# Seven PSUM banks for the first layer, and one group of small matmuls a round in the banks of slots 3 to 6

## The chip, the cores and the metric

The kernel runs on one core of a Trainium2 chip. The metric is device time in microseconds, the median of the runs shown. The program is one block in which each of the five engines has its own list of instructions, executed in order; they meet only at semaphores.

## The reference, cut to what matters

The input is 16 images. Each becomes 1024 tokens of 64 channels, and these run through one block:

```
h = patches @ W.T + b + pos_embed                                 # embed, 64 -> 64
h = h + attn(layernorm(h))    # 8 heads of 8: k, v = per-head layernorms; out = q @ (k.T @ v)/1024, + q
u = layernorm(h)
logits = u @ gate_w + gate_b                                      # 16 experts, the best 2 with softmax weights
moe = sum over the 2 of weight * (relu(u @ w1[e] + b1[e]) @ w2[e] + b2[e])
h = h + layernorm(u + moe) * gamma + beta
```

All is float32. The kernel computes all 16 experts for every token and weights them (zero for 14 of them). That is 16 chunks of 128 hidden units for each of two tiles of 512 tokens.

## The kernel before, in words

**Batches in a pipeline.** One batch is one image. A loop over steps `s` from -3 to 18 is written out on every engine; in step `s` the experts of batch `s` are computed, while batches `s + 1`, `s + 2` and `s + 3` go through gating, attention and embedding, and `s - 1` to `s - 3` through the last layernorm and the store. Everything up to the step numbers is fixed in the source.

**Rounds and slots.** A step has four rounds. In a round TensorE computes eight first-layer products of 128 hidden units by 512 tokens (`hidden`, L936), one a *slot* (slot 0 to 7); even slots are tile 0 and use the upper 64 rows of the array, odd ones tile 1 and the lower 64, so two neighbours run side by side. Slots 1, 3 and 5 go to ScalarE for the ReLU (L527) and then to GpSimd for the gate (L388); slots 0, 2, 4, 6 and 7 go to VectorE, which does both in one instruction (L744). The gated slots lie in SBUF, and the second layer (`combine`, L947, with two bias matmuls a step, L954) takes them one round later and sums them in the bank `py`. A float32 matmul stands as two rows in the trace, so a round's first layer is one group "x16" of L936, and its second layer one of L947.

**Banks.** PSUM has eight banks of 512 float32 a partition. Five (`ps0` to `ps4`) are a ring for the slots: a slot waits until the slot five places earlier has been read, slot 5 for slot 0, 6 for 1, 7 for 2. One is `py`. Two, `pm` and `pa`, serve all small matmuls: embedding (`embed_patches`, L860), the transposes (`turn_tokens` L869, `turn_x` L903, `turn_gates` L922, `tokens_again` L963), the gate's logits (L909), and the attention matrix (`gram` L876, `times_v` L882, `times_k` L887, `attention` L894).

**The order on TensorE.** In each round: the first layer, a group of small matmuls, the second layer of the round before, and in rounds 0 and 1 a further group of small ones: `turn_x` | `gate_logits`, `gram`; `turn_tokens`, `times_v` | `times_k`, `embed_patches`; `tokens_again`, `attention`; `turn_gates` twice.

**The order on VectorE.** In each round first what reads `pm` and `pa`, then five slots, then work that needs only SBUF: the heads' sums, means and squares (L589 to L618), the scales (L626 to L642), the two best experts (L701 to L726), the statistics for the second layernorm (L674, L682). One batch's embedding is read by `add_position` (L585), its attention matrix by `attention_matrix` and `add_identity` (L654, L662), its attention by `scale_attention` (L667).

**GpSimd** gates its three slots a round, and adds the attention to `h` (L330), centres the tokens (L324), adds beta and the residual, and computes the two experts' softmax (L335 to L356).

Of the kernel before, what the change touches and what calls it, by code (L numbers as in the profile page):

```python
# [53 lines left out]
SRING = 5  # L54
# [27 lines left out]
def tower(nc, patches, tok_w, pos, vectors, kv_weight, kv_bias, per_row, w1, w2, b2, fixed, out):  # L82
    with ExitStack() as ctx:
# [107 lines left out]
        ps = [ctx.enter_context(nc.psum_tensor(f"ps{i}", [P, W], F32)) for i in range(SRING)]  # L191
        py = ctx.enter_context(nc.psum_tensor("py", [P, W], F32))
        pa = ctx.enter_context(nc.psum_tensor("pa", [P, W], F32))
        pm = ctx.enter_context(nc.psum_tensor("pm", [P, W], F32))
# [42 lines left out]
        def wait(eng, s, value):  # L237

            if value > 0:
                eng.wait_ge(s, value)  # L240

# [66 lines left out]
        def _(pool):  # L308
# [18 lines left out]
            def add_attention(k, par):  # L327
                pool.wait_ge(osc_ready, k + 1)
                wait(pool, hb_ready, k)
                nc.gpsimd.tensor_tensor(h2[:, :], osc[:, :], h[par][:, :], ALU.add).then_inc(h2_ready, 1)  # L330
# [60 lines left out]
            def gate_burst(s, par, r):  # L391
                for n in POOL_SLOTS:
                    gate_chunk(s, par, r * BURST + n)
                    if r == 3 and n == POOL_SLOTS[0] and has(s + 2):
                        shift_again(s + 2)

            def step(s, par):
                for r in range(ROUNDS):
                    if has(s):
                        gate_burst(s, par, r)  # L400
                    elif r == 3 and has(s + 2):
                        shift_again(s + 2)
# [7 lines left out]
                    if r == 2 and has(s + 2):  # L410
                        add_attention(s + 2, par)
                    if r == 2 and has(s + 1):
                        weigh_experts(s + 1)
                    if r == 3 and has(s + 3):
                        center_tokens(s + 3, 1 - par)
# [6 lines left out]
        def _(act):  # L422
# [26 lines left out]
            def copy_ht(k):  # L449
                act.wait_ge(ht_turned, k + 1)  # L450
                wait(act, attended, k)
                nc.scalar.activation(ht[:, :], pm[:, :], ACT.Copy).then_inc(ht_copied, 1)

            def copy_t(k):
                act.wait_ge(t_done, k + 1)
                nc.scalar.activation(tm[:, :], pa[0:C + 1, 128:128 + C], ACT.Copy).then_inc(t_copied, 1)
# [19 lines left out]
            def copy_x(k, par):  # L476
# [3 lines left out]
                nc.scalar.activation(xs[par][:, :], pm[:, :], ACT.Copy).then_inc(xs_ready, 1)  # L480
# [8 lines left out]
            def copy_gates(k, par, half):  # L489
                act.wait_ge(g_turned, 2 * k + half + 1)  # L490
                wait(act, y_pairs, CHUNKS * (k - 1))
                nc.scalar.activation(gt[par][:, half * W:(half + 1) * W], (pm, pa)[half][:, :],
# [28 lines left out]
            def relu(s, q):  # L521
# [5 lines left out]
                nc.scalar.activation(rl[n % RRING][:, :], ps[g % SRING][:, :], ACT.Relu,  # L527
# [6 lines left out]
            def step(s, par):  # L534
                for r in range(ROUNDS):
                    if r == 3 and has(s + 2):
                        root_again(s + 2)
                    if has(s):
                        relu_burst(s, r)
                    if r == 0 and has(s + 2):  # L540
                        roots(s + 2)
                    if r == 0 and has(s + 1):
                        copy_x(s + 1, 1 - par)
                    if r == 0 and has(s - 1):
                        copy_y(s - 1)
                    if r == 1 and has(s + 2):
                        copy_t(s + 2)
                        copy_ht(s + 2)
                    if r == 1 and has(s - 2):
                        square_last(s - 2)  # L550
                        root_last(s - 2)
                        scale_last(s - 2)
                    if r == 2 and has(s + 3):
                        square_heads(s + 3)
                    if r == 2 and has(s + 1):
                        spread_gates(s + 1)
                    if r == 3 and has(s + 2):
                        normalise_again(s + 2)
# [3 lines left out]
                    if r == 3 and has(s + 3):  # L562
                        square_tokens(s + 3)
# [4 lines left out]
        def _(dve):  # L568
# [13 lines left out]
            def add_position(k, par):  # L582
                dve.wait_ge(embedded, k + 1)
                wait(dve, h2_ready, k - 1)
                nc.vector.tensor_tensor(h[par][:, :], pm[:, :], posb[:, :], ALU.add).then_inc(h_ready, 1)  # L585
# [62 lines left out]
            def copy_m(k):  # L648
                dve.wait_ge(m_done, k + 1)
                nc.vector.tensor_copy(maug[:, :], pa[0:C + 1, 0:C + 1]).then_inc(m_copied, 1)  # L650

            def attention_matrix(k):
                dve.wait_ge(kv_done, k + 1)
                nc.vector.tensor_tensor(am0[:, :].rearrange("p (n c) -> p n c", n=2),  # L654
                                        pa[:, 256:256 + C].unsqueeze(1).to_broadcast([P, 2, C]),
# [8 lines left out]
            def scale_attention(k, par):  # L664
                dve.wait_ge(attended, k + 1)
                wait(dve, h2_ready, k)
                nc.vector.tensor_tensor(blocks(osc), blocks(pa), per_block(rstd1[par]),  # L667
# [25 lines left out]
            def add_gate_bias(k):  # L693
                dve.wait_ge(logits_done, k + 1)
                nc.vector.tensor_tensor(experts(logit), pm[:, 0:T * NE].rearrange("p (t e) -> p t e", e=NE),
# [39 lines left out]
            def gate_chunk(s, par, q):  # L735
# [8 lines left out]
                nc.vector.scalar_tensor_tensor(hg[g % GRING][:, :], ps[g % SRING][:, :], nb1[:, c:c + 1],  # L744
# [35 lines left out]
            def add_ffn(k):  # L780
# [3 lines left out]
                nc.vector.tensor_tensor(yc[:, :], pm[:, :], xn[k % 3][:, :], ALU.add).then_inc(yc_ready, 1)  # L784
# [5 lines left out]
            def gate_burst(s, par, r):  # L790
                for n in range(BURST):
                    if n not in POOL_SLOTS:
                        gate_chunk(s, par, r * BURST + n)
                    if r == 3 and n == 2 and has(s + 2):
                        scale_again(s + 2)

            def step(s, par):
                for r in range(ROUNDS):
                    if r == 1 and has(s + 2):
                        copy_m(s + 2)  # L800
                    if r == 1 and has(s + 1):
                        add_gate_bias(s + 1)
                    if r == 2 and has(s + 2):
                        attention_matrix(s + 2)
                        add_identity(s + 2)
                    if r == 2 and has(s + 3):
                        add_position(s + 3, 1 - par)
                    if r == 3 and has(s - 1):
                        add_ffn(s - 1)
                    if has(s):  # L810
                        gate_burst(s, par, r)
                    elif r == 3 and has(s + 2):
                        scale_again(s + 2)
                    if r == 0 and has(s + 2):
                        token_scale(s + 2, par)
                        head_denominators(s + 2)
                        invert_heads(s + 2)
                        normalise_heads(s + 2)
                    if r == 0 and s == -2:
                        kv_diagonals()  # L820
                    if r == 1 and has(s + 1):
                        top_values(s + 1)
                        top_gap(s + 1)
                        top_places(s + 1)
                        places_as_floats(s + 1)
                        mark_experts(s + 1)
                    if r == 1 and has(s - 2):
                        invert_last(s - 2)
                    if r == 1 and s == -1:
                        out_bias()  # L830
                    if r == 2 and has(s + 2):
                        scale_attention(s + 2, par)
                    if r == 2 and has(s + 1):
                        first_weight(s + 1)
                    if r == 2 and has(s + 3):
# [4 lines left out]
                    if r == 2 and s == -2:  # L840
                        centre_out_weights()
                    if r == 2 and has(s + 2):
# [3 lines left out]
                    if r == 3 and has(s + 3):  # L846
                        head_squares(s + 3)
                        token_squares(s + 3)
# [6 lines left out]

# [205 lines left out]
```

## Time and profile before

| | us |
|---|---|
| median of 3 runs (lowest, highest) | 678.01 (676.53, 678.45) |
| the profiled execution | 675.29 |
| its span, first to last instruction | 673.1 |
| TensorE busy in the span | 621.1 (92%) |
| VectorE busy | 447.0 (66%) |
| GpSimd busy | 403.5 (60%) |
| ScalarE busy | 333.1 (49%) |

A row of the timeline gives the start in microseconds from the span's first instruction, the time from the start of the first to the end of the last instruction merged in it, engine, line and operation, output and inputs with their shapes, and the count; in brackets the idle time of the engine before it and what ended it. A matmul's end is modelled and lies beyond the start of the next one, so lengths of groups on TensorE are best taken from one group's start to the next one's start. The granted TensorE clock was at its half level (0.5) up to some 60 us and at full level (1.0) from there to 660 us.

### The profile page before, as it was taken

The page shows a single profiled execution, that of the slowest core. Times are in us where ns is not written, and L with a number is a line of the kernel's source. Part 1 is how long each engine was busy: PE and PEld are TensorE (multiplying, and loading weights), DVE is VectorE, ACT ScalarE, POOL GpSimd, SP SyncE. Part 2 cuts the span into 40 slices and gives each one's busy share as a digit, 9 for nine tenths or more (in the row PEclk, how much of TensorE's full clock was granted, in tenths as well). Part 3 has the DMA queues.
Part 4 walks back from the last instruction along what each step waited for, and adds up shares of the span by engine and source line. Part 5 has one row for each costly group of instructions (what it writes and reads, how often), then busy time and mean ns, then how long its engine had stood idle before and what let it go on. Part 6 is the DMA issues. An engine that isn't in the chain of part 4 may idle for free.

```text
span 673.1 us, 10705 instructions
## 1 busy us (share of the span) xinstructions
PE 621.1 (92%) x3136; PEld 306.5 (46%) x3136; DVE 447.0 (66%) x1373; ACT 333.1 (49%) x930; POOL 403.5 (60%) x397
## 2 busy tenths in 40 slices
PE   1357999999999999999999999999999999999990
PEld 1254545445544545445444545454444544444440
DVE  3576876768686776778586776778587676664440
ACT  1205263555455565555456564545556555544525
POOL 2224664656657675776667575765667576675553
PEclk9757999999999999999999999999999999999996
DMA  5000000000100001010100001010000000000000
GB/s 174 16 16 1 18 1 16 1 1 0 32 1 33 0 1 33 0 32 2 32 1 24 10 0 33 1 33 0 32 1 6 12 1 18 0 17 1 16 17 31
DMA packets 5867, 11.21 MB, mean 17 GB/s; under 512 B 1041, under 2 KB 1330, under 8 KB 5682
## 3 DMA queue, kind: packets, MB, share of 16 engines
q1 hardware_dynamic: 5426, 10.24, 4.7%
q8 instruction: 26, 0.43, 0.3%
q10 hardware_dynamic: 288, 0.25, 0.1%
q14 instruction: 31, 0.25, 0.1%
q0 software_dynamic: 96, 0.04, 0.0%
HBM read 6.33 MB, written 4.19 MB: 16 GB/s over the span
## 4 chain that ended last, share of the span: by engine, by line
PE 87%; issue 3%; POOL 1%; DVE 0%; POOLq 0%; ACT 0%
PE ps L936 37%; PE py L947 33%; PE pm L909 2%; PE pa L876 2%; PE py L954 2%; PE pa L894 2%; PE pm L860 2%; PE pm L922 1%; PE pm L963 1%; PE pm L869 1%; PE pm L903 1%; PE pa L922 1%; PE pa L887 1%; POOL yg L374 1%; POOL hg L388 0%
## 5 line engine op out<-in xcount | busy, mean ns | idle before, releaser
L388 POOL TENSOR_TENSOR hg<-rl,gt 128x512 f32<-128x512 f32 x192 | 240.1, 1276 | 199.1 <-ACT rl L527 199.1
L744 DVE SCALAR_TENSOR_TENSOR hg<-ps,nb,gt 128x512 f32<-128x512 f32 x320 | 232.4, 746 | 68.5 <-PE ps L936 51.2
L936 PE MATMUL ps<-xs,w1f 64*128 64x512 f32 x1024 | 259.6, 613 | 0.0
L947 PE MATMUL py<-hg,w2s 128*64 128x512 f32 x1024 | 236.3, 598 | 0.0
L527 ACT ACTIVATE rl<-ps,b1s 128x512 f32<-128x512 f32 x192 | 130.4, 686 | 136.8 <-PE ps L936 136.6
L936 PEld LDWEIGHTS ps<-xs,w1f 64*128 64x128 f32 x1024 | 124.6, 187 | 112.6 <-issue 101.6
L947 PEld LDWEIGHTS py<-hg,w2s 128*64 128x64 f32 x1024 | 67.9, 136 | 121.0 <-issue 111.1
L432 ACT ACTIVATE sq<-hc 128x512 f32<-128x512 f32 x16 | 10.1, 632 | 81.7 <-DVE hc L606 81.7
L472 ACT ACTIVATE xn<-h,shift,rstd 128x64 f32<-128x64 f32 x128 | 44.3, 434 | 1.1 <-POOL shift L362 1.1
L618 DVE TENSOR_REDUCE ss<-sqt 128x8 f32<-128x512 f32 x16 | 11.0, 686 | 41.5 <-ACT sqt L437 41.5
L517 ACT ACTIVATE yn<-yc,rstd 128x64 f32<-128x64 f32 x128 | 32.5, 337 | 7.3 <-DVE rstd L788 7.3
L498 ACT ACTIVATE yt<-py 128x512 f32<-128x512 f32 x16 | 9.6, 598 | 52.9 <-PE py L947 52.9
L330 POOL TENSOR_TENSOR h<-osc,h 128x512 f32<-128x512 f32 x16 | 20.4, 1276 | 23.7 <-DVE osc L667 23.5
L335 POOL TENSOR_TENSOR egap<-fixed_sb,gap 128x8 f32<-128x8 f32 x16 | 26.4, 1649 | 13.3 <-DVE gap L707 13.3
L503 ACT ACTIVATE sq<-yc 128x64 f32<-128x64 f32 x128 | 30.8, 248 | 0.9 <-DVE yc L784 0.9
L650 DVE COPY maug<-pa 65x65 f32<-65x65 f32 x16 | 3.6, 222 | 40.1 <-PE pa L876 40.1
L876 PE MATMUL pa<-naug 128*65 128x65 f32 x256 | 20.0, 236 | 7.9 <-DVE naug L642 7.9
L374 POOL TENSOR_TENSOR yg<-yn,vectors_sb 128x512 f32<-128x512 f32 x16 | 20.5, 1279 | 10.9 <-ACT yn L517 10.9
L860 PE MATMUL pm<-wt,xin 128*128 128x128 f32 x128 | 19.7, 301 | 6.8 <-DMA wt<-in_tok_w 6.7
L485 ACT ACTIVATE spread<-gates 128x1024 f32<-128x1024 f32 x16 | 17.0, 1060 | 16.3 <-POOL gates L356 16.3
L503 ACT ACTIVATION_READ_ACCUMULATOR sq<-yc 128x1 f32 x128 | 24.8, 194 | 0.0
L368 POOL TENSOR_TENSOR hb<-h,vectors_sb 128x512 f32<-128x512 f32 x16 | 23.2, 1449 | 1.7
(98 smaller groups left out, 640.1 us busy)
## 6 DMA issues: line engine op xcount, KB each, us to landing
xin<-in_patches SPq DMA_DIRECT2D x16, 256.0 KB, 2.6
out<-res SPq DMA_DIRECT2D x16, 256.0 KB, 2.0
w1f<-in_w SPq DMA_DIRECT2D x1, 1024.0 KB, 5.0
w2f<-in_w SPq DMA_DIRECT2D x1, 512.0 KB, 5.8
posb<-in_pos SPq DMA_DIRECT2D x1, 256.0 KB, 3.8
fixed_sb<-in_fixed ACTq DMA_DIRECT2D x1, 140.0 KB
vectors_sb<-in_vectors ACTq DMA_DIRECT2D x1, 104.0 KB, 4.4
wt<-in_tok_w POOLq DMA_DIRECT2D x2, 16.0 KB, 4.6
```

The lines of the kernel that those rows point to most:

```text
L335: nc.gpsimd.tensor_tensor(egap[:, :], euler[:, :], gap[:, :], ALU.pow).then_inc(egap_ready, 1)
L374: nc.gpsimd.tensor_tensor(blocks(yg), blocks(yn), over_blocks(gam), ALU.mult).then_inc(yg_ready, 1)
L388: nc.gpsimd.tensor_tensor(hg[g % GRING][:, :], rl[n % RRING][:, :], gt[par][:, tile_of(q)], ALU.mult).then_inc(gated_pool, 1)
L472: last = nc.scalar.activation(xn[k % 3][:, block_of(t)], h2[:, block_of(t)], ACT.Identity, bias=shift2[:, t:t + 1], scale=rstd2[:, t:t + 1])
L503: last = nc.scalar.activation(sq3[:, block_of(t)], yc[:, block_of(t)], ACT.Square, accum_out=ss3[:, t:t + 1])
L517: last = nc.scalar.activation(yn[:, block_of(t)], yc[:, block_of(t)], ACT.Copy, scale=rstd3[:, t:t + 1])
L527: nc.scalar.activation(rl[n % RRING][:, :], ps[g % SRING][:, :], ACT.Relu, bias=b1s[:, c:c + 1]).then_inc(relu_done, 1)
L744: nc.vector.scalar_tensor_tensor(hg[g % GRING][:, :], ps[g % SRING][:, :], nb1[:, c:c + 1], gt[par][:, tile_of(q)], ALU.max, ALU.mult).the ...
L860: last = nc.tensor.matmul(pm[:, j * P:(j + 1) * P], xin[par][:, j * P:(j + 1) * P], wt[:, :], start=True, stop=True)
L876: last = nc.tensor.matmul(pa[0:C + 1, 0:C + 1], naug[:, t, :], naug[:, t, :], start=(t == 0), stop=(t == T - 1))
L936: nc.tensor.matmul(ps[g % SRING][:, :], w1f[rows, c * P:(c + 1) * P], xs[par][rows, :], start=True, stop=True).then_inc(s_done, 1)
L947: last = nc.tensor.matmul(py[tile * C:(tile + 1) * C, :], w2s[:, c * C:(c + 1) * C], hg[(g + tile) % GRING][:, :], start=c == 0, stop=c == ...
```

## The change

The first layer gets seven banks, `ps0` to `ps6`; slot `n` of every round is in bank `n`, and slot 7 in bank 0. `pm` and `pa` are gone: the small matmuls write to `ps3` to `ps6`, between the second layer of one round and the first layer of the next. So slot 7 waits for slot 0 of its own round to be read, slot 0 for slot 7 of the round before, and the slots 1 to 6 for the same slot of the round before; slots 3 to 6 wait also for the reader of the small result that lay in their bank (`small_read`).

On TensorE a round is now first layer, second layer, one group of small matmuls. A batch's `embed_patches` comes one round earlier than before, its `turn_tokens` three and its `gram` one (both now in the step of the embedding), its `attention` one, its `gate_logits` one later. The other engines' lists are rearranged to fit: on VectorE every round begins with the five slots, and all other work follows behind them; the sums and means of a batch move to round 0, its squares to round 1, its scales (`token_scale` to `normalise_heads`) to round 2, all of step `s` for batch `s + 3`. On GpSimd `center_tokens` moves behind the slots of round 0, `add_attention` from round 2 to round 1, `shift_again` from between the slots of round 3 to behind them. On ScalarE the squares, roots and copies move with their producers, and `root_again` and `normalise_again` to the end of round 3. The number and the shapes of all instructions stay as they were.

The core of the diff (left out: the same bank names in the readers, the list of ScalarE, the waits of the remaining small matmuls):

```diff
-SRING = 5
+BANKS = BURST - 1
...
+        def bank_of(g):
+            return g % BURST % BANKS
...
@@ GpSimd @@
             def step(s, par):
                 for r in range(ROUNDS):
                     if has(s):
-                        gate_burst(s, par, r)
-                    elif r == 3 and has(s + 2):
-                        shift_again(s + 2)
+                        for n in POOL_SLOTS:
+                            gate_chunk(s, par, r * BURST + n)
+                    if r == 0 and has(s + 3):
+                        center_tokens(s + 3, 1 - par)
...
+                    if r == 1 and has(s + 2):
+                        add_attention(s + 2, par)
...
@@ VectorE @@
             def step(s, par):
                 for r in range(ROUNDS):
...
+                    if has(s):
+                        for n in range(BURST):
+                            if n not in POOL_SLOTS:
+                                gate_chunk(s, par, r * BURST + n)
+                    if r == 0 and has(s + 2):
                         attention_matrix(s + 2)
                         add_identity(s + 2)
+                    if r == 0 and has(s + 3):
                         add_position(s + 3, 1 - par)
                         head_sums(s + 3, 1 - par)
                         token_sums(s + 3)
                         token_mean(s + 3)
                         center_heads(s + 3, 1 - par)
+                    if r == 1 and has(s + 1):
+                        add_gate_bias(s + 1)
+                    if r == 1 and has(s + 2):
+                        scale_attention(s + 2, par)
+                    if r == 1 and has(s - 2):
+                        invert_last(s - 2)
+                    if r == 1 and has(s + 1):
+                        top_values(s + 1)
+                        top_gap(s + 1)
+                    if r == 1 and has(s + 3):
+                        head_squares(s + 3)
+                        token_squares(s + 3)
...
+                    if r == 2 and has(s + 1):
+                        top_places(s + 1)
+                        places_as_floats(s + 1)
+                        mark_experts(s + 1)
+                        first_weight(s + 1)
+                    if r == 2 and has(s + 3):
+                        token_scale(s + 3, 1 - par)
+                        head_denominators(s + 3)
+                        invert_heads(s + 3)
+                        normalise_heads(s + 3)
...
+                    if r == 3 and has(s + 2):
                         statistics(s + 2, 0)
                         statistics(s + 2, 1)
                         aggregate(s + 2)
+                    if r == 3 and has(s + 3):
+                        copy_m(s + 3)
+                    if r == 3 and has(s - 1):
+                        add_ffn(s - 1)
+                    if r == 3 and has(s + 2):
+                        scale_again(s + 2)
...
@@ TensorE @@
             def hidden(s, par, q):
                 g = STEP * s + q
+                r, n = divmod(q, BURST)
                 c = q // TILES
-                if g >= SRING and on_pool(g - SRING):
-                    pe.wait_ge(relu_done, pool_gated(g - SRING))
-                elif g >= SRING:
-                    pe.wait_ge(gated_dve, dve_gated(g - SRING))
+                if n == BURST - 1:
+                    slot_read(g - n)
+                elif g >= BURST:
+                    slot_read(g - 1 if n == 0 else g - BURST)
+                small_read(s, r, n)
...
             def step(s, par):
                 for r in range(ROUNDS):
                     if has(s):
                         first_layer(s, par, r)
...
                     if r == 0 and has(s - 1):
                         second_layer(s - 1, 1 - par, ROUNDS - 1)
                     elif has(s) and r > 0:
                         second_layer(s, par, r - 1)
+                    if r == 0 and has(s + 2):
+                        times_v(s + 2)
+                    if r == 0 and has(s + 3):
+                        embed_patches(s + 3, 1 - par)
+                    if r == 0 and has(s + 2):
+                        times_k(s + 2)
                     if r == 0 and has(s + 1):
+                        turn_x(s + 1)
+                    if r == 1 and has(s + 1):
                         gate_logits(s + 1, 1 - par)
                     if r == 1 and has(s + 2):
+                        attention(s + 2)
+                    if r == 2 and has(s + 3):
+                        turn_tokens(s + 3)
+                    if r == 3 and has(s + 1):
+                        turn_gates(s + 1, 0)
+                        turn_gates(s + 1, 1)
+                    if r == 3 and has(s + 3):
+                        gram(s + 3)
+                    if r == 3 and has(s - 1):
+                        tokens_again(s - 1)
```

## Rows read from the trace of the kernel before

**Rows 1.** The page's busy times, and the chain that ended last by engine.

```profile
PE 621.1 (92%) x3136; PEld 306.5 (46%) x3136; DVE 447.0 (66%) x1373; ACT 333.1 (49%) x930; POOL 403.5 (60%) x397
...
PE 87%; issue 3%; POOL 1%; DVE 0%; POOLq 0%; ACT 0%
```

**Rows 2.** Stretches from one round 0 to the next: first step, a middle one, 13, 14.

```profile
55.74:93.71 37.97, 36.59 (x177) 18.01 (x176) 26.78 (x84) 18.87 (x40) 22.38 (x22) 0.94 0.02 8
322.71:360.87 38.16, 38.16 (x198) 18.65 (x196) 27.45 (x86) 20.66 (x58) 25.12 (x24) 1.00 0.05 15
551.71:588.56 36.85, 36.85 (x191) 17.73 (x189) 24.11 (x78) 19.61 (x56) 23.58 (x23) 1.00 0.02 8
588.56:622.47 33.91, 33.91 (x159) 14.91 (x157) 18.35 (x52) 15.63 (x42) 21.88 (x21) 1.00 0.02 9
```

**Rows 3.** Timeline of TensorE, from round 3 of one step to round 2.

```profile
313.85 4.32 PE L936 MATMUL ps<-xs,w1f 64*128 64x512 f32 x16
318.10 0.66 PE L922 MATMUL pm<-fixed_sb,spread 128*128 128x128 f32 x4
...
319.13 3.65 PE L947 MATMUL py<-hg,w2s 128*64 128x512 f32 x16
322.71 3.94 PE L936 MATMUL ps<-xs,w1f 64*128 64x512 f32 x16
326.59 0.66 PE L903 MATMUL pm<-fixed_sb,xn 128*128 128x128 f32 x4
327.17 3.65 PE L947 MATMUL py<-hg,w2s 128*64 128x512 f32 x16
...
341.76 0.43 PE L887 MATMUL pa<-tm,kvaug 65*128 65x64 f32 x2
342.04 1.11 PE L860 MATMUL pm<-wt,xin 128*128 128x128 f32 x8
343.08 2.41 PE L936 MATMUL ps<-xs,w1f 64*128 64x512 f32 x9
```

**Rows 4.** Timeline of VectorE: five slots of round 0, and two of round 3.

```profile
323.87 3.98 DVE L744 SCALAR_TENSOR_TENSOR hg<-ps,nb,gt 128x512 f32<-128x512 f32 x5 [0.97 <-PE ps L936]
...
315.40 1.40 DVE L744 SCALAR_TENSOR_TENSOR hg<-ps,nb,gt 128x512 f32<-128x512 f32 x2
```

**Rows 5.** Timeline of VectorE and GpSimd in rounds 1 and 2: small work.

```profile
310.38 0.69 DVE L667 TENSOR_TENSOR osc<-pa,rstd 128x512 f32<-128x512 f32 x1 [0.32 <-PE pa L894]
...
311.09 0.64 DVE L589 TENSOR_REDUCE hsum<-h 128x64 f32<-128x512 f32 x1
311.15 1.28 POOL L330 TENSOR_TENSOR h<-osc,h 128x512 f32<-128x512 f32 x1 [0.53 <-DVE osc L667]
...
311.90 0.58 DVE L595 TENSOR_SCALAR hmean<-hsum 128x64 f32<-128x64 f32 x1
...
312.52 0.68 DVE L606 TENSOR_TENSOR hc<-h,hmean 128x512 f32<-128x512 f32 x1
...
313.13 1.10 DVE L674 BATCH_NORM_STATS2 halves<-h 128x6 f32<-128x64 f32 x8
...
337.80 0.70 DVE L701 MAX8 top<-logit 128x8 f32<-128x16 f32 x8
...
342.24 0.29 DVE L654 TENSOR_TENSOR am<-pa,fixed_sb 128x128 f32<-128x128 f32 x1 [1.51 <-PE pa L887]
342.56 0.29 DVE L662 TENSOR_TENSOR am<-am,fixed_sb 128x128 f32<-128x128 f32 x1
343.18 0.69 DVE L585 TENSOR_TENSOR h<-pm,posb 128x512 f32<-128x512 f32 x1 [0.33 <-PE pm L860]
```

**Rows 6.** Single lines of VectorE: duration in ns, lowest/median/highest, first and last start.

```profile
L595 DVE TENSOR_SCALAR hmean<-hsum x16: 184/578/630, 10.5 to 540.9; 128x64 f32<-128x64 f32 x16
...
L632 DVE SCALAR_TENSOR_TENSOR den<-std,hstd x16: 224/627/631, 14.2 to 556.9; 128x64 f32<-128x64 f32 x16
...
L707 DVE TENSOR_TENSOR gap<-top x16: 172/173/174, 40.0 to 603.4; 128x8 f32<-128x8 f32 x16
```

More of the change, by code:

```diff
@@ L409, in step @@
                         gate_sum(s + 1)
-                    if r == 2 and has(s + 2):
-                        add_attention(s + 2, par)
                     if r == 2 and has(s + 1):
                         weigh_experts(s + 1)
-                    if r == 3 and has(s + 3):
-                        center_tokens(s + 3, 1 - par)
+                    if r == 3 and has(s + 2):
+                        shift_again(s + 2)
                     if r == 3 and has(s - 2):
@@ L552, in step @@
                         scale_last(s - 2)
+                    if r == 1 and has(s + 3):
+                        roots(s + 3)
                     if r == 2 and has(s + 3):
-                        square_heads(s + 3)
+                        copy_ht(s + 3)
                     if r == 2 and has(s + 1):
                         spread_gates(s + 1)
-                    if r == 3 and has(s + 2):
-                        normalise_again(s + 2)
                     if r == 3 and has(s + 1):
@@ L561, in step @@
                         copy_gates(s + 1, 1 - par, 1)
-                    if r == 3 and has(s + 3):
-                        square_tokens(s + 3)
+                    if r == 3 and has(s + 2):
+                        root_again(s + 2)
+                        normalise_again(s + 2)
             pipeline(act, step)
@@ L804, in step @@
+                    if r == 0 and has(s + 2):
                         attention_matrix(s + 2)
                         add_identity(s + 2)
-                    if r == 2 and has(s + 3):
+                    if r == 0 and has(s + 3):
                         add_position(s + 3, 1 - par)
[L808 to L826, printed above, removed]
@@ L854, in _, with slot_read, bank_after_slot @@
             pe.wait_ge(sparse_in, 2 * 16)
+            def slot_read(g):
+                if on_pool(g):
+                    pe.wait_ge(relu_done, pool_gated(g))
+                else:
+                    pe.wait_ge(gated_dve, dve_gated(g))
+            def bank_after_slot(s, r, n):
+                if has(s):
+                    slot_read(STEP * s + r * BURST + n)
             def embed_patches(k, par):
                 pe.wait_ge(loaded, 16 * (k + 1))
-                wait(pe, ht_copied, k)
+                bank_after_slot(k - 3, 0, 5)
+                wait(pe, g_copied, 2 * k - 4)
                 for j in range(TT):
-                    last = nc.tensor.matmul(pm[:, j * P:(j + 1) * P], xin[par][:, j * P:(j + 1) * P],
+                    last = nc.tensor.matmul(ps[5][:, j * P:(j + 1) * P], xin[par][:, j * P:(j + 1) * P],
                                             wt[:, :], start=True, stop=True)
@@ L886, in times_k @@
                 pe.wait_ge(t_copied, k + 1)
-                nc.tensor.matmul(pa[:, 256:256 + C], kaug[:, :], tm[:, :], start=True,
+                bank_after_slot(k - 2, 0, 4)
+                wait(pe, yc_ready, k - 3)
+                nc.tensor.matmul(ps[4][:, 0:C], kaug[:, :], tm[:, :], start=True,
                                  stop=True).then_inc(kv_done, 1)
@@ L914, in turn_gates @@
                 pe.wait_ge(spread_ready, k + 1)
+                bank_after_slot(k - 1, 3, 6 - half)
                 if half == 0:
-                    pe.wait_ge(h_ready, min(k + 3, B))
-                    wait(pe, yc_ready, k - 1)
+                    pe.wait_ge(ht_copied, min(k + 3, B))
                 else:
@@ L935, in hidden @@
                 rows = slice(q % TILES * C, (q % TILES + 1) * C)
-                nc.tensor.matmul(ps[g % SRING][:, :], w1f[rows, c * P:(c + 1) * P], xs[par][rows, :],
+                nc.tensor.matmul(ps[bank_of(g)][:, :], w1f[rows, c * P:(c + 1) * P], xs[par][rows, :],
                                  start=True, stop=True).then_inc(s_done, 1)
@@ L980, in step @@
                         first_layer(s, par, r)
-                    if r == 0 and has(s + 1):
-                        turn_x(s + 1)
-                    if r == 1 and has(s + 2):
-                        turn_tokens(s + 2)
-                        times_v(s + 2)
-                    if r == 2 and has(s - 1):
-                        tokens_again(s - 1)
-                    if r == 2 and has(s + 2):
-                        attention(s + 2)
-                    if r == 3 and has(s + 1):
-                        turn_gates(s + 1, 0)
-                        turn_gates(s + 1, 1)
                     if r == 0 and has(s - 1):
```

154 lines of the change are left out of this document (77 added, 77 removed).

## The prediction

> **What bounds the kernel now.** I read the busy times and the chain first: TensorE is busy 92% of the span and holds 87% of the chain [rows 1]. The windows say what "busy" hides: a middle step lasts 38.16 us and TensorE's rows cover all of it, at full clock, while VectorE is busy 27.45 and GpSimd 25.12 of it [rows 2]. Since modelled ends cover short waits, the loss has to be read from starts. On TensorE's timeline a round's second layer, 16 rows of 512 columns, takes 3.58 from its start to the next group's (319.13 to 322.71). The first layer, 16 rows of 512 columns too, takes 3.88 in round 0 (322.71 to 326.59), as it does in rounds 1 and 2, and 4.25 in round 3 (313.85 to 318.10) [rows 3]. So it waits for its ring: .3 in three rounds, .65 in round 3, 1.55 a step. The waits are for slots 5 and 7, which need slots 0 and 2 of the same round read. VectorE starts slot 0 at 1.16 behind the round's first matmul (322.71 to 323.87) and takes .75 (3.98 for five at the pace of the data; two without waiting take 1.40, so the second starts .65 behind the first) [rows 3, 4]. Everything else on TensorE is matmuls that stay. That is all there is to gain: 1.55 of 38.16.
>
> **What the change does to the sum.** Against the profiled execution of 675.29 us; the median of the runs shown lies 2.7 above it, which I add at the end.
>
> *The groups that stay.* Of 38.16 the first layers take 15.89 (3 x 3.88 + 4.25); second layers and small groups take the other 22.27. Their number and shapes stay, they are only regrouped, and hand-overs between groups of different shape are about .1 each on either side of the comparison. I carry 22.3, with .2 either way.
>
> *The first layer without a wait.* 3.6, from the second layer's 3.58. Slots 1 to 6 now need slots read a round earlier: free. Slot 7 needs slot 0 of its own round, and is due one pair before the end: two passes of .43 and .1 of hand-over, so at 2.65 behind the round's start. Slot 0 is read at 1.16 + .75, and about .05 later (VectorE's own dependent pair, 342.24 + .29 to 342.56, needs .03 [rows 5]) slot 7 may go: 1.96, well before 2.65. In a round in which VectorE is free at 1.16, the ring costs nothing: 3.6, a gain of .28, or of .65 in round 3.
>
> *Where VectorE is not free.* Every round on VectorE now begins with the slots, but the small work *behind* the slots of the round before needs the small matmuls, and these now stand directly in front of the next first layer. So that work runs while the first layer runs, and slot 0 queues behind it. Slot 7 then waits on TensorE, with slot 6 going alone beside it, and the second layer behind it, whose operands are ready, waits too. If slot 7 starts at t, the round's first layer lasts t + 1.05 (its two passes, a restart and the hand-over).
>
> Round 1 (behind round 0's small work). Let T be the start of `times_k`. The next round starts at T + .28 + .58 = T + .86 (341.76 to 342.04; `turn_x` 326.59 to 327.17) [rows 3]. VectorE reads its product at T + .48 (342.24), the identity follows at +.32 (342.56), `add_position` .2 later (a .29 instruction, overlapped by .08), takes .69, and the heads' sums start .03 behind it [rows 5]. From the sums to `center_heads` it takes 1.43 in the row (311.09 to 312.52), but .39 of this is `hmean` at .58 where it can be .18 [rows 5, 6]: it ends just when GpSimd's addition does (311.15 + 1.28 = 312.43). I take 1.04, since GpSimd, behind its slots of round 0, now waits for this very chain. `center_heads` holds VectorE for .61 (312.52 to 313.13) [rows 5]. In all .48 + .32 + .2 + .72 + 1.04 + .61 = 3.37; with the slot's .75 and .05, slot 7 goes at T + 4.17 = 3.3 behind the round's start. First layer: 4.35, in place of 3.88. With GpSimd in the way it would be 4.75; with an idle VectorE 3.6.
>
> Round 2 (behind round 1's). `scale_attention` starts .1 behind the round's start, as `add_position` does (343.08 to 343.18) [rows 3, 5], and takes .69, overlapped by .08: .7. A small reciprocal adds .1, the eight maxima .75 (337.80 on) [rows 5]: 1.55. Then `top_gap`, .17 in every row [rows 6], and the two reductions of squares at about .6 each (as `hsum`, .64). Here GpSimd is in the way: its `add_attention` now starts right behind `scale_attention`, as it did at 310.38 + .69 to 311.15, and runs 1.28 [rows 5], so from .88 to 2.16. No row shows `top_gap` under it. Two rows bound it: `hmean` under this same addition ended with it [rows 5]; and an instruction of VectorE that takes nothing from GpSimd's path, such as the reductions, loses nothing. `den`, with two inputs from SBUF like `top_gap`, takes .22 at best and .63 in the median [rows 6]. I take the nearest, `hmean`: `top_gap` ends with the addition, and the reductions start at 2.15 in place of 1.65. Slot 0 is then read from 3.35 to 4.1, slot 7 goes at 4.15, and the first layer lasts 5.2; without the wait for GpSimd, 4.7.
>
> The Trainium skill has a rule for this (SBUF — State Buffer, "Who interferes with whom"): a VectorE instruction with two SBUF inputs contends with a GpSimd instruction that reads SBUF, the one that comes second blocks for the whole of the other, and `tensor_reduce` never contends on this chip. By it `top_gap` waits and 5.2 holds; were it not so, 4.7. The rows of `hmean` and `den` agree with it.
>
> Round 3 and round 0. Behind round 2's slots VectorE has about 5 us of scales and experts' marks (none of it waits for TensorE); it is through about 1.6 to 1.8 behind round 3's start, and slot 0 then is read by 2.5: just in time for 2.65. In front of round 0 stands only `add_ffn` (.1 + .6) and a reciprocal: through at .8, in time. 3.6 each.
>
> *The sum.* 3.6 + 4.35 + 5.2 + 3.6 = 16.75 in place of 15.89, with .15 for `turn_x` and its like now handing over to a first layer: 39.15 in place of 38.16, +1.0 a step. It counts in steps 1 to 12, in which batches `s + 2` and `s + 3` exist: +12.
>
> Steps 13 to 15 have no new batch to embed. VectorE's chain in front of round 1 falls away, that of round 2 too (from step 14), and what is left is .28 in each of four rounds: -1.1 a step. Batch 15's `gram` and `turn_tokens` are already done before step 13 (1.6 less there: .58 as `turn_x`, and an estimate of 1 from the 1.04 of `embed_patches` [rows 3]), against .4 for `top_gap` and .7 for `times_k`, which now waits for the copy behind `times_v` uncovered. Together -3.8.
>
> The fill: before, the first first-layer matmul starts at 55.74, behind chains of single instructions [rows 2]. The chain of batch 0 stays the same; more of batch 2 lies before it, in the shadow of VectorE's and GpSimd's gating work. In step 0 what `gram` and `gate_logits` cost behind the first round (at half clock, TensorE 36.59 busy of 37.97) is partly already done. I put both together at -1.5, and bound them by +4 and -5. The end (from the last second layer on) is the same chain.
>
> 675.29 + 12 - 3.8 - 1.5 = 682; with 2.7 for the median, 684.7. I say 685.
>
> **The rivals.**
>
> *A, the lock does not touch `top_gap`* (8 elements; its 16 rows never vary [rows 6], but none of them lies under a 1.28 addition). Round 2 is 4.7, the step +.5, steps 1 to 12 +6; sum 676, median 679: no change that can be told. Half of the way to it would come from a `hmean` or a reduction .2 faster in each round.
>
> *B, the ring wins: faster.* Its place is VectorE's queue in front of slot 0 of rounds 1 and 2. Decisive is whether slot 0's read starts before 1.85 (2.65 - .75 - .05) behind the round's start; then all four first layers take 3.6, a step 36.85, which is -1.3 for 12 steps, with -3.8 and -1.5: 654, median 657. If only one of the two rounds gets there, it is about 670. For it: VectorE is idle 10.7 of 38.16 [rows 2], so there is room, if the order left it. Against it: the rows put 3.4 and 2.6 to 3.1 us of VectorE's work behind the last small matmul.
>
> *C, GpSimd gets late as well.* It gates round 0's slots behind ScalarE's ReLUs, which now stand behind `normalise_again`; if a gate (or its 1.28 like) still runs when `hmean` or the identity is due, round 1 costs .4 more, and if round 2's scales are blocked longer, round 3 exceeds its 2.65, by up to .5. Then +1.9 a step, 23 in all: 693, median 695. For it: GpSimd's chain has no slack that I could read to better than half a microsecond in round 3. Against: in round 0 it should be idle .9 us before the identity.
>
> *D, it does not do what it says*: the ring's .28 was not a wait but the cost of the shape, and remains. Then every round is .28 longer than I count: 14 us on top in 12 steps and the tail, about 698. Against: round 3, with VectorE late, is longer by just what VectorE is late.
>
> **How the numbers follow.** Forecast .43; A .17; B .20 (all of it .08, half .12); C .13; D .07. A comparison of this kernel can tell about .3%, 2 us, from no change. The forecast's own range is 681 to 690. B's half lies at 670, C at 695; the range that leaves out the whole of B, D and an outlying part of C is 670 to 696. Slower by over 2 us: the forecast less its lower edge, C, D and a third of A: .66. Same: most of A and a little of the forecast: .15. Faster: B less a little: .19.
>
> **What would show it.** After: the first layer's start-to-start by round 3.6, 4.35, 5.2, 3.6 (round 0 to 3); a step of 39.1; VectorE's first slot of rounds 1 and 2 at about 2.5 and 3.35 behind the round's start, with `hmean` at .18 and `top_gap` at about .65. A `top_gap` of .17 speaks for A; first layers of 3.6 in rounds 1 and 2 for B and would make the prediction wrong in its sign; round 3 over 4 and `hmean` at .58 for C; 3.88 in round 0 for D.

## The result, and the profile after

The changed kernel takes 678.83 us (median of 20 runs), the kernel before in the same comparison 676.50 (20 runs): a ratio of 1.0031, 95% interval 1.0021 to 1.0040. In this comparison it is slower, by 2.3 us between the medians. That is less than the kernel before's own executions differ: 674.78 to 678.75 here, and its medians beside the experiments below are 676.95, 678.25 and 678.46. Forecast were 685 against 678.01, a ratio of 1.010. The sign is right, the size three times too large. The profiled executions are 678.71 and 675.29 us, spans 676.5 and 673.1.

Windows of the kernel after: first step, a middle one, 13 and 14; columns as before (length, then busy time and instructions of PE, PEld, DVE, ACT, POOL, clock, DMA).

```profile
55.76:92.88 37.12, 34.96 (x179) 15.89 (x178) 26.81 (x83) 15.07 (x32) 22.69 (x22) 1.00 0.04 8
325.95:364.79 38.84, 38.47 (x199) 17.12 (x198) 26.70 (x85) 19.80 (x58) 25.11 (x24) 1.00 0.04 15
559.02:593.95 34.93, 34.62 (x171) 14.64 (x170) 23.47 (x72) 17.37 (x51) 23.28 (x23) 1.00 0.02 8
593.95:626.74 32.79, 32.79 (x159) 13.07 (x158) 19.10 (x53) 17.73 (x53) 23.21 (x23) 1.00 0.02 9
```

Against [rows 2]: a middle step is .68 longer (38.84 for 38.16), step 0 .85 shorter, steps 13 and 14 1.9 and 1.1 shorter. The first step begins at the same point (55.76 for 55.74). The 12 middle steps make +8.1, step 0 makes -.8, and what follows from step 13 to the end -3.9: together +3.4, the difference of the spans.

The middle step on TensorE, kernel after (L982 first layer, L993 second):

```profile
325.92 3.70 PE L982 MATMUL ps<-xs,w1f 64*128 64x512 f32 x16
329.55 3.65 PE L993 MATMUL py<-hg,w2s 128*64 128x512 f32 x16
333.14 0.33 PE L896 MATMUL ps<-kvaug,maug 65*65 65x64 f32 x2
...
334.25 0.33 PE L903 MATMUL ps<-tm,kvaug 65*128 65x64 f32 x2
334.42 0.61 PE L921 MATMUL ps<-fixed_sb,xn 128*128 128x128 f32 x4
334.96 4.52 PE L982 MATMUL ps<-xs,w1f 64*128 64x512 f32 x16
339.41 1.08 PE L993 MATMUL py<-hg,w2s 128*64 128x512 f32 x4
...
345.84 3.70 PE L982 MATMUL ps<-xs,w1f 64*128 64x512 f32 x14
349.91 1.12 PE L982 MATMUL ps<-xs,w1f 64*128 64x512 f32 x2 [0.38 <-DVE hg L744]
350.96 3.65 PE L993 MATMUL py<-hg,w2s 128*64 128x512 f32 x16
354.55 0.66 PE L877 MATMUL ps<-fixed_sb,hcen 128*128 128x128 f32 x4
355.13 3.70 PE L982 MATMUL ps<-xs,w1f 64*128 64x512 f32 x16
358.77 3.65 PE L993 MATMUL py<-hg,w2s 128*64 128x512 f32 x16
```

The first layers, from their start to the next group's start, are 3.63, 4.45, 5.12 and 3.64, where the kernel before had 3.88 three times and 4.25 ([rows 3] and the prediction). In round 2 the last two of 16 rows, slot 7, stand apart, with VectorE's slot as what they waited for: this row names the wait. VectorE in front of the rounds 1 and 2, the same step:

```profile
334.62 0.29 DVE L654 TENSOR_TENSOR am<-ps,fixed_sb 128x128 f32<-128x128 f32 x1 [3.56 <-PE ps L903]
...
336.73 0.18 DVE L595 TENSOR_SCALAR hmean<-hsum 128x64 f32<-128x64 f32 x1
...
337.56 3.38 DVE L744 SCALAR_TENSOR_TENSOR hg<-ps,nb,gt 128x512 f32<-128x512 f32 x5
...
345.94 0.69 DVE L667 TENSOR_TENSOR osc<-ps,rstd 128x512 f32<-128x512 f32 x1 [0.68 <-PE ps L912]
...
346.66 0.66 DVE L701 MAX8 top<-logit 128x8 f32<-128x16 f32 x8
347.36 0.65 DVE L707 TENSOR_TENSOR gap<-top 128x8 f32<-128x8 f32 x1
347.93 0.67 DVE L613 TENSOR_REDUCE hss<-sq 128x64 f32<-128x512 f32 x1
...
349.12 3.37 DVE L744 SCALAR_TENSOR_TENSOR hg<-ps,nb,gt 128x512 f32<-128x512 f32 x5
```

Slot 0 is read 2.6 behind the start of round 1 (334.96 to 337.56) and 3.3 behind that of round 2 (345.84 to 349.12), where VectorE could read it at 1.16 [rows 3, 4]; all five slots are then read without a pause (3.38 for 3.98). `hmean` is at .18, `top_gap` at .65. GpSimd's addition at the same time:

```profile
346.71 1.26 POOL L335 TENSOR_TENSOR h<-osc,h 128x512 f32<-128x512 f32 x1 [1.83 <-DVE osc L667]
```

It ends at 347.97, `top_gap` at 348.01, like `hmean` under it in [rows 5].

### The profile page after: what moved, and what is told of

It is laid out like the page before. It is cut to its first block, busy times and chain, and to the rows that moved or that the text cites. A ratio compares the mean times of both kernels' runs of the same rounds, so it can differ in the third digit from the quotient of the medians.

```text
span 676.5 us, 10945 instructions
## 1 busy us (share of the span) xinstructions
PE 623.4 (92%) x3136; PEld 283.1 (42%) x3136; DVE 439.8 (65%) x1373; ACT 320.8 (47%) x930; POOL 403.9 (60%) x397
## 4 chain that ended last, share of the span: by engine, by line
PE 78%; issue 6%; DVE 5%; POOL 1%; ACT 1%; DVEq 0%; POOLq 0%
PE py L993 32%; PE ps L982 30%; PE ps L943 2%; PE ps L930 2%; PE ps L912 2%; PE py L1000 2%; PE ps L866 2%; PE ps L887 2%; DVE hg L744 2%; DVE hss L613 1%; DVE top L701 1%; PE ps L877 1%; PE ps L921 1%; PE ps L1011 1%; POOL yg L379 1%
## 5 line engine op out<-in xcount | busy, mean ns | idle before, releaser
L982 PE MATMUL ps<-xs,w1f 64*128 64x512 f32 x1024 | 262.9, 605 | 5.4 <-DVE hg L744 5.4
L744 DVE SCALAR_TENSOR_TENSOR hg<-ps,nb,gt 128x512 f32<-128x512 f32 x320 | 226.6, 745 | 31.2 <-PE ps L982 19.2
L993 PE MATMUL py<-hg,w2s 128*64 128x512 f32 x1024 | 236.6, 598 | 0.0
L982 PEld LDWEIGHTS ps<-xs,w1f 64*128 64x128 f32 x1024 | 101.4, 186 | 126.8 <-issue 101.1
L993 PEld LDWEIGHTS py<-hg,w2s 128*64 128x64 f32 x1024 | 67.8, 136 | 157.6 <-issue 105.8
L527 ACT ACTIVATE rl<-ps,b1s 128x512 f32<-128x512 f32 x192 | 118.1, 678 | 9.4 <-PE ps L982 9.4
L328 POOL TENSOR_TENSOR hcen<-h,nmean 128x512 f32<-128x512 f32 x16 | 23.1, 1443 | 61.2 <-DVE nmean L601 61.2
L695 DVE TENSOR_TENSOR logit<-ps,vectors_sb 128x128 f32<-128x128 f32 x16 | 4.7, 293 | 61.0 <-PE ps L930 61.0
L492 ACT ACTIVATE gt<-ps 128x512 f32<-128x512 f32 x32 | 17.5, 595 | 53.9 <-PE ps L943 53.9
L654 DVE TENSOR_TENSOR am<-ps,fixed_sb 128x128 f32<-128x128 f32 x16 | 4.7, 292 | 51.5 <-PE ps L903 51.4
L452 ACT ACTIVATE ht<-ps 128x512 f32<-128x512 f32 x16 | 9.5, 593 | 49.8 <-PE ps L877 49.8
L943 PE MATMUL ps<-fixed_sb,spread 128*128 128x128 f32 x128 | 18.4, 289 | 11.4 <-ACT spread L485 11.4
L650 DVE COPY maug<-ps 65x65 f32<-65x65 f32 x16 | 3.6, 223 | 37.4 <-PE ps L887 37.4
```

The costliest lines, as they stand in the source:

```text
L328: nc.gpsimd.tensor_tensor(blocks(hcen), blocks(h[par]), per_block(nmean1), ALU.add).then_inc(hcen_ready, 1)
L527: nc.scalar.activation(rl[n % RRING][:, :], ps[bank_of(g)][:, :], ACT.Relu, bias=b1s[:, c:c + 1]).then_inc(relu_done, 1)
L744: nc.vector.scalar_tensor_tensor(hg[g % GRING][:, :], ps[bank_of(g)][:, :], nb1[:, c:c + 1], gt[par][:, tile_of(q)], ALU.max, ALU.mult).th ...
L943: last = nc.tensor.transpose(ps[6 - half][:, j * P:(j + 1) * P], spread[:, b * P:(b + 1) * P], eye[:, :])
L982: nc.tensor.matmul(ps[bank_of(g)][:, :], w1f[rows, c * P:(c + 1) * P], xs[par][rows, :], start=True, stop=True).then_inc(s_done, 1)
L993: last = nc.tensor.matmul(py[tile * C:(tile + 1) * C, :], w2s[:, c * C:(c + 1) * C], hg[(g + tile) % GRING][:, :], start=c == 0, stop=c == ...
```

## The experiments

All reorder the changed kernel, which computes the whole result in each. Ratios are to the kernel before, run beside them on the same chip; a "step" is a middle one, from its round 0 to the next.

### Slot 0 earlier in VectorE's list

Round 1 (`e_round1`). In the same edit ScalarE's `copy_y` moves in front of `square_heads`, so that the second layer need not wait for it; whether it would have waited was not tried. The lines of VectorE:

```diff
                         for n in range(BURST):
-                            if n not in POOL_SLOTS:
+                            if n not in POOL_SLOTS and (n or r not in (1,)):
...
                         add_position(s + 3, 1 - par)
+                    if r == 0 and has(s):
+                        gate_chunk(s, par, BURST)
+                    if r == 0 and has(s + 3):
                         head_sums(s + 3, 1 - par)
```

> The changed kernel, but VectorE reads slot 0 of round 1 between add_position and head_sums of round 0's small work, and ScalarE copies y before it squares the heads. Theory (VectorE's small work in front of slot 0 makes slot 7 late): the first layer of round 1 falls from 4.46 to 3.63 us, the others stay at 3.63, 5.12 and 3.63, the step goes from 38.84 to 38.0, the time by 13 x 0.83 to 668 us. Rival (the slot that shares a bank inside its round costs this by itself, whoever reads when): 4.46 stays, 678.8. Rival (the wait only moves on, to y_copied or to the next round): round 1 at 3.63, but a later first or second layer longer by as much, over 676.

667.54 us, ratio .986 (.983 to .989). First layers 3.63, 3.63, 5.13, 3.63; step 38.02. The whole .83 is back and nothing in the step waits in its place: the bank that slots 0 and 7 share inside a round costs nothing if slot 0 is read in time (here 1.16 behind the round's start).

Round 2 (`e_round2`, without the move on ScalarE):

```diff
-                            if n not in POOL_SLOTS:
+                            if n not in POOL_SLOTS and (n or r not in (2,)):
...
                         top_values(s + 1)
+                    if r == 1 and has(s):
+                        gate_chunk(s, par, 2 * BURST)
+                    if r == 1 and has(s + 1):
                         top_gap(s + 1)
```

> The changed kernel, but VectorE reads slot 0 of round 2 between top_values and top_gap. Theory: the first layer of round 2 falls from 5.12 to 3.63; round 3 then starts 1.5 earlier, VectorE is not through its scales when its slot 0 is there (free some 2.4 behind the round's start in place of 1.1), so round 3 goes from 3.63 to about 4.25; step 38.84 to 38.0, time about 667.5. Nothing given back: step 37.35, 659. Rival (shared bank by itself): no change, 678.8. top_gap now falls behind GpSimd's addition and takes 0.17 to 0.25 in place of 0.65.

669.99 us, ratio .989 (.987 to .992). TensorE from round 2 on:

```profile
341.60 3.70 PE L985 MATMUL ps<-xs,w1f 64*128 64x512 f32 x16
345.24 3.65 PE L996 MATMUL py<-hg,w2s 128*64 128x512 f32 x16
348.82 0.66 PE L880 MATMUL ps<-fixed_sb,hcen 128*128 128x128 f32 x4
349.41 4.54 PE L985 MATMUL ps<-xs,w1f 64*128 64x512 f32 x16
353.88 3.65 PE L996 MATMUL py<-hg,w2s 128*64 128x512 f32 x16
```

Round 2 is at 3.64; round 3, starting 1.5 earlier, meets VectorE at its scales and grows to 4.47. So 1.49 is gained and .84 of it given back one round later; expected was .62. One row that bears on the rest is VectorE's conversion of the experts' places. It runs under GpSimd's gates and ends with the third of them (348.84 + 1.08 and 346.14 + 3.75), so it takes 1.08, where it takes .42 in the same step of the changed kernel and .17 in the kernel before:

```profile
348.84 1.08 DVE L718 CAST topf<-topi 128x16 f32<-128x16 uint32 x1
346.14 3.75 POOL L393 TENSOR_TENSOR hg<-rl,gt 128x512 f32<-128x512 f32 x3 [0.31 <-ACT rl L527]
```

How much of the .84 is due to it was not tried.

Both (`e_round12`), and slot 0 of round 3 too (`e_round123`, behind `invert_heads`):

> Both of the edits before. Theory: first layers 3.63, 3.63, 3.63 and about 4.25; step 37.15; time about 656.5. The gains of the two add up, less what round 3 gives back once. Rival (wait only moves on): over 670.

`e_round12`: 658.20 us, ratio .972 (.970 to .975): first layers 3.63, 3.63, 3.63, 4.46; step 37.36. The two gains add up (.82 and .66 of a step make 1.48).

> Both edits, and slot 0 of round 3 is read between invert_heads and normalise_heads. Theory: all four first layers at 3.63, a step of 36.5 (what TensorE needs, its rows without a gap), time 648. Rival (another engine's chain takes over: GpSimd, with 25 us of work in 36.5, or ScalarE, whose ReLUs come late): first layers at 3.63 in some rounds, a second layer or a small group waiting, step over 37, time over 655.

`e_round123`: 647.86 us, ratio .957 (.954 to .959): 3.63 in all four rounds, a step of

```profile
309.44:345.97 36.53, 36.53 (x198) 16.72 (x200) 26.30 (x86) 19.92 (x58) 24.77 (x24) 1.00 0.05 15
```

GpSimd (24.77 of it busy) and ScalarE (19.92) take nothing over: TensorE's rows cover the whole step.

### top_gap behind the reductions

```diff
                         top_values(s + 1)
-                        top_gap(s + 1)
...
                         token_squares(s + 3)
+                    if r == 1 and has(s + 1):
+                        top_gap(s + 1)
```

> The changed kernel, but VectorE computes top_gap behind the two reductions of squares instead of in front of them. Theory (top_gap waits for GpSimd's addition, which holds the path to SBUF that its second input needs): the reductions run under the addition, top_gap comes behind it and takes 0.17 in place of 0.65; the first layer of round 2 falls from 5.12 to 4.65, the step from 38.84 to 38.4, the time by 12 to 13 x 0.48 to 672.8. Rival (top_gap is slow for another reason, or the reductions wait for GpSimd in its place): its 0.65 stays or the reductions grow, first layer 5.1, 678.8.

670.97 us, ratio .991 (.988 to .994); VectorE:

```profile
342.46 0.67 DVE L613 TENSOR_REDUCE hss<-sq 128x64 f32<-128x512 f32 x1
343.05 0.68 DVE L618 TENSOR_REDUCE ss<-sqt 128x8 f32<-128x512 f32 x1
343.64 0.16 DVE L707 TENSOR_TENSOR gap<-top 128x8 f32<-128x8 f32 x1
```

The reductions run at their usual .67 under GpSimd's addition (341.94 to 343.21 here), `top_gap` behind it at .16. Round 2's first layer is 4.51, .61 shorter; round 3, which starts earlier, gives back .12 (3.75 for 3.63), and the step is 38.35. The Trainium skill's rule (SBUF — State Buffer, "Who interferes with whom": a VectorE instruction with two SBUF inputs contends with a GpSimd instruction that reads SBUF, `tensor_reduce` on this chip never does) agrees with these rows.

### What a group of small matmuls costs by itself

These start from `e_round123`, where no first layer waits, so that TensorE's own rows are the step. `r123_split1` puts one small group into the middle of a second layer, `r123_split2` also `gate_logits` into round 1's. The edit for the first:

```diff
                 for c in range(r * BURST // TILES, (r + 1) * BURST // TILES):
                     combine(s, par, c)
+                    if r == 2 and c % (BURST // TILES) == 1 and has(s - 1):
+                        tokens_again(s - 1)
...
-                    if r == 3 and has(s - 1):
+                    if r == 3 and s == B:
                         tokens_again(s - 1)
```

> The kernel with slot 0 read early in rounds 1 to 3 (no first layer waits, step 36.53), but tokens_again stands in the middle of round 3's second layer, so one more group of small matmuls stands by itself. Theory (a group by itself costs an entry and an exit against one that joins another: 0.20 to hand over to 512-column matmuls in place of 0.11 or 0.06 to the next small one, and 0.06 for its first matmul): step +0.15 to 0.2, to 36.7; time +2.5, to 650.3. Rival (groups cost nothing by themselves, the steps of before and after differ for another reason): step 36.53, 647.9.

651.34 us, ratio .962 (.959 to .964), step 36.82 for 36.53:

```profile
340.86 1.94 PE L1002 MATMUL py<-hg,w2s 128*64 128x512 f32 x8
342.73 0.66 PE L1020 MATMUL ps<-fixed_sb,yt 128*128 128x128 f32 x4
343.31 1.94 PE L1002 MATMUL py<-hg,w2s 128*64 128x512 f32 x8
345.18 1.09 PE L952 MATMUL ps<-fixed_sb,spread 128*128 128x128 f32 x8
```

The layer stands in two halves of 1.87 in place of one of 3.58, and the group takes .58, where it takes .53 at the end of another.

> As r123_split1, and gate_logits stands behind the third of the four parts of round 1's second layer: two more groups than in the kernel with slot 0 read early, as many (six) as in the kernel before the change. Theory: step +0.3 to 0.4, to 36.85; time +5, to 652.7. Rival: 36.53, 647.9.

655.57 us, ratio .968 (.965 to .970), step 37.09. So .28 for each group that breaks a layer. The other way (`r123_merge`), `turn_tokens` joins round 1's group, in the bank of slot 4 (left out: the bank's name, its waits, and ScalarE's copy of it, which moves too):

```diff
-                    if r == 2 and has(s + 3):
+                    if r == 1 and has(s + 3):
                         turn_tokens(s + 3)
```

> The kernel with slot 0 read early in rounds 1 to 3, but turn_tokens joins round 1's group of small matmuls (behind attention, into the bank of slot 4; ScalarE copies it in front of scale_last), so that round 2 has no small group: three groups a step. Theory: step -0.15 to -0.2, to 36.36; time -2, to 645.7. Rival (ScalarE or the bank of slot 4 makes round 2's first layer wait): its first layer over 3.63, time 648 or more.

649.64 us, ratio .959 (.957 to .961): no gain. Round 2 no longer has a group, but round 3 starts earlier, meets VectorE again, and its first layer is 3.93; step 36.68. Without these .30 it would be 36.38. So slot 0 of round 3 was put further ahead (`r123_merge2`), and `e_round123` was run once more beside it (`r123_again`):

```diff
+                    if r == 2 and has(s):
+                        gate_chunk(s, par, 3 * BURST)
                     if r == 2 and has(s + 3):
                         token_scale(s + 3, 1 - par)
...
-                    if r == 2 and has(s):
-                        gate_chunk(s, par, 3 * BURST)
```

> As r123_merge, but VectorE reads slot 0 of round 3 in front of token_scale instead of behind invert_heads, 0.7 us earlier in its list. Theory (the group saved is worth 0.15, and r123_merge lost 0.30 of first layer only because slot 0 was read too late for a round 3 that starts earlier): all first layers 3.63, step 36.38, time 646. Rival (round 3's longer first layer comes from another wait): 3.93 stays, step 36.68, 649.6.

> The kernel with slot 0 read early in rounds 1 to 3 once more, beside r123_merge2 on the same chip: step 36.53, time 647.9; a difference to r123_merge2 of 12 x 0.15, about 2 us, if the group by itself costs that, none otherwise.

646.42 us, ratio .953 (.951 to .955), beside 647.48, ratio .955 (.953 to .957). The intervals of the ratios overlap, though the five times of the one (645.23 to 646.53) lie under the five of the other (646.64 to 647.96). The steps tell them apart:

```profile
308.70:345.08 36.38, 36.38 (x198) 16.52 (x197) 26.44 (x85) 19.80 (x58) 24.85 (x24) 1.00 0.05 16
309.35:345.88 36.53, 36.53 (x197) 16.72 (x196) 26.32 (x85) 19.95 (x58) 24.80 (x24) 1.00 0.05 15
```

All first layers are 3.63 in both. A group of small matmuls between two layers costs .15 by itself. `r123_merge2` is the best version found, 4.7% under the kernel before.

## Why the prediction was right or wrong

**Right, and shown:** the place. Slot 0 "queues behind" VectorE's small work in rounds 1 and 2: forecast first layers of 3.6, 4.35, 5.2 and 3.6 were measured as 3.63, 4.45, 5.12 and 3.64, their sum 16.84 for 16.75. `e_round1` and `e_round2` took the queue away round by round, and the loss went with it. `hmean` at .18 and `top_gap` at .65 came as worked out; rival A (the lock does not touch `top_gap`) has fallen with `e_gap`, worth .5 a step. One ground that the prediction gave against A is weaker than it looks: `hmean`'s row shows one input (`hmean<-hsum`), so of its two rows only `den`'s could agree with a rule for two SBUF inputs.

Rival B's point of decision (slot 0's read started before 1.85) is what the moved slots reached: the ring wins if VectorE's list lets it, as `e_round123` shows, but not in this change. Six rounds lie on both sides of it:

| run, round | slot 0's read behind the round's start | first layer |
|---|---|---|
| `e_round123`, 3 | 1.80 (336.21 to 338.01) | 3.63 |
| `e_gap`, 3 | 1.90 (349.74 to 351.65) | 3.75 |
| `r123_merge`, 3 | 2.17 (337.48 to 339.66) | 3.93 |
| changed kernel, 1 | 2.60 | 4.45 |
| `e_round2`, 3 | 2.62 (349.41 to 352.03) | 4.47 |
| changed kernel, 2 | 3.28 | 5.12 |

From 1.90 on a first layer lasts as long as the prediction's sum says, the read's start plus .75, .05 and 1.05 (in `r123_merge` that read took .65, and the layer is .1 shorter than this sum). C did not occur (`hmean` at .18, round 3 at 3.64). D fell with the rounds 0 and 3: read at the same 1.16, slot 0 leaves 3.88 in round 0 of the kernel before and 3.63 here, so .25 of the old .28 was the ring's wait. This also bounds what the old five banks could have given with a better list alone: their rounds 0 to 2 read slot 0 at 1.16 already, so an earlier read of it could have given back round 3's .37 (4.25 to 3.88) at most.

**Wrong:** the size, in the step on the groups that stay. The prediction carried 22.3, "with .2 either way", and added ".15 for `turn_x` and its like now handing over to a first layer". Measured is 38.84 - 16.84 = 22.00 for the second layers and small groups, .27 *less* than the 22.27 before. The second layers stayed at 15.2; the small groups fell from 7.1 to 6.8. Six groups of small matmuls a step had become four, and a group costs .15 by itself (`r123_merge2`); two fewer make -.3. Against 22.27 + .15 that is .42 too high in each of 12 steps, 5.0 us, more than the whole error of the sum. The rows to see it by stood in [rows 3]: `turn_x`, four rows alone between two layers, takes .58 (326.59 to 327.17), while two groups of four such rows that stand together take 1.03 (318.10 to 319.13), .13 less than twice .58.

The smaller terms: first layers +.09 a step (+1.1 us in 12); steps 13 to 15 and the end -3.9 for -3.8; the fill and step 0 -.8 for -1.5. From the 6.7 forecast for the profiled execution: 6.7 - 5.0 + 1.1 + .7 - .1 = 3.4, as measured. Two of these need a caution. The -3.9 is near in part by luck: in steps 13 and 14 the small groups fell by 1.4 where .9 was forecast, and the first layers of the last three steps by 2.7 where it was 2.9. And step 0 holds a difference that is not the change's alone: the clock's rise, shown in the last section.

**Wrong as well:** adding 2.7 to get from the profiled execution to the median. The three runs that gave 678.01 were high in a spread of 674.78 to 678.75; over 20 runs the median is 676.50, 1.2 above the profiled execution, and in the kernel after it is .1 above. So of the 5.9 us between 684.7 and 678.83 the sum has 3.3 and this step 2.6. It is also why 3.4 between the profiled executions is 2.3 between the medians.

## What to carry to other kernels

A deeper ring moves the wait, it doesn't end it: look for what stands in the reader's list in front of the read that the last slot needs, and put that one read ahead of the rest; here one instruction of VectorE moved in each of three rounds (and one copy on ScalarE) was worth 4.6%, and the seven banks without that gained nothing. The same move with the five banks was not run. When groups of matmuls are merged or split, count the groups and price the entry and the exit from two rows; here a term of .15 a step had the wrong sign, and that was most of the error. And after each wait removed, look one round on: in `e_round2` and in `r123_merge` the gain met VectorE again in the next round.

## What the runs showed of the hardware that was not expected

The windows of the fill seem to show TensorE's granted clock (the third number from the end) at half level in the kernel before and at full level in the kernel after:

```profile
26.00:60.10 34.10, 17.07 (x69) 12.88 (x70) 20.75 (x92) 12.65 (x33) 10.34 (x13) 0.50 0.03 8
```
```profile
26.00:55.40 29.40, 13.56 (x73) 12.30 (x73) 19.26 (x89) 9.51 (x25) 8.44 (x11) 1.00 0.04 10
```

The durations do not bear the second out. The 16 rows of `gram` in the fill of the kernel before, in that of the kernel after, and in a middle step of the kernel after:

```profile
36.80 2.00 PE L876 MATMUL pa<-naug 128*65 128x65 f32 x16
```
```profile
28.39 2.02 PE L887 MATMUL ps<-naug 128*65 128x65 f32 x16 [2.41 <-DVE naug L642]
...
363.28 1.11 PE L887 MATMUL ps<-naug 128*65 128x65 f32 x16
```

They take 2.00 and 2.02 in the two fills, and 1.11 at full level. So at 28 us TensorE ran at half speed in the kernel after too, and the 1.00 of that window is not the level that its rows ran at: a clock column has to be held against durations before anything is built on it. What does differ is when the clock rose. The first layer of step 0, before and after:

```profile
55.74 6.47 PE L936 MATMUL ps<-xs,w1f 64*128 64x512 f32 x16
```
```profile
55.73 3.70 PE L982 MATMUL ps<-xs,w1f 64*128 64x512 f32 x16
```

After, it runs at full level from its start, in 3.70 as in a middle step; before, it begins at half level and reaches full level at some 60 us. (Half level held there from 26 us on, not from the span's start: at 19.87 the eight rows of `embed_patches` took 1.13, as they do in a middle step.) The first layers start at the same point, but this is in step 0's .85. How much of the .85 it makes is open: after, TensorE then waits until 60.53 for its next group. In `e_round123`, where the clock stands at .50 from 55 to 57 us and at .84 from 57 to 60, round 0's first matmul and that next group are the same 4.80 apart. Why the clock rose at different times was not tried.
